# Sixteen copies of a key table in device memory, and a broadcast whose partitions read different copies

## What was changed

`key_rows` becomes a table of sixteen equal copies. In the first stage SyncE issues the store of the keys sixteen times, once for each copy, ahead of the stores of `breaks_rows`, and waits for 27 stores where it waited for 12. In the third stage the load of `key_b` reads copy p mod 16 for partition p, where all partitions read the same 1024 bytes. The number of loads, their size and their 128 packets of 1 KB stay.

```diff
-        key_rows = dram("key_rows", [TILES, P], u8)
+        COPIES = 16
+        key_rows = dram("key_rows", [COPIES, TILES, P], u8)
...
-                    sp.dma_start(key_rows.rearrange("(b p) f -> p b f", p=BROWS), keys_b[:, :, :]).then_inc(tabled, 16)
+                    for c in range(COPIES):
+                        sp.dma_start(key_rows[c].rearrange("(b p) f -> p b f", p=BROWS), keys_b[:, :, :]).then_inc(tabled, 16)
...
-                    sp.wait_ge(tabled, 12 * 16)
+                    sp.wait_ge(tabled, (11 + COPIES) * 16)
...
-                        sp.dma_start(key_b[a.slot][:, :], key_rows[ds(a.tiles(0), GT), :].rearrange(
-                            "t e -> (t e)").unsqueeze(0).to_broadcast([P, GT * P])).then_inc(key_in[a.slot], 16)
+                        sp.dma_start(key_b[a.slot][:, :], key_rows[:, ds(a.tiles(0), GT), :].rearrange(
+                            "c t e -> c (t e)").unsqueeze(0).to_broadcast([P // COPIES, COPIES, GT * P])).then_inc(
+                            key_in[a.slot], 16)
```

## The program it belongs to

```python
q = (h @ Wq).reshape(n, H, DK)
k = (h @ Wk).reshape(n, H, DK)
v = (h @ Wv).reshape(n, H, DK)
e = jnp.einsum('ehd,ehd->eh', k[src], q[dst]) / np.sqrt(DK).astype(np.float32)
m = jax.ops.segment_max(e, dst, num_segments=n)
ex = jnp.exp(e - m[dst])
z = jax.ops.segment_sum(ex, dst, num_segments=n)
attn = ex / z[dst]
a = jax.ops.segment_sum(attn[:, :, None] * v[src], dst, num_segments=n)
o = a.reshape(n, DM) @ Wo
x = _layernorm(h + o, ln1_g, ln1_b)
f = jax.nn.relu(x @ W1 + b1) @ W2 + b2
return _layernorm(x + f, ln2_g, ln2_b)      # and outside: layernorm(x + this)
```

## The kernel as it stood

| what | value |
|---|---|
| time, median of 3 runs (lowest to highest) | 2575.88 us (2575.72 to 2580.92) |
| the profiled execution: its time, its span | 2573.34 us, 2571.6 us |
| busy over the span: TensorE, VectorE, ScalarE, GpSimd | 2201.6 (86%), 2245.4 (87%), 1664.5 (65%), 1518.9 us (59%) |
| stretch 900 to 1200 us, busy of 300 us: TensorE, VectorE, ScalarE, GpSimd | 276.00, 284.69, 281.55, 211.75 us |
| the same stretch: busy share of the 16 DMA engines, rate | 0.99, 369 GB/s |
| packets of DMA over the span; of them under 512 bytes | 250503; 36808 |
| load of `key_b`, 105 times: issue to landing, min, median, max | 3.2, 7.7, 8.8 us |

### Profiler output for the unedited kernel

How to read it: one execution, slowest core, us unless ns; L and a number is a source line. 1 busy time by engine, 2 the same in 40 slices (tenths; PEclk the granted TensorE clock), 3 DMA queues, 4 the chain that set the end, 5 groups by cost and what they waited for, 6 DMA issues and landing times. The chain is left out here.

```text
span 2571.6 us, 40296 instructions
## 1 busy us (share of the span) xinstructions
PE 2201.6 (86%) x7863; PEld 1304.4 (51%) x7863; DVE 2245.4 (87%) x4092; ACT 1664.5 (65%) x6103; POOL 1518.9 (59%) x1612
## 2 busy tenths in 40 slices
PE   3999999689989999999999999999976577788775
PEld 2887888545444444444444444444533344444443
DVE  6998777499999999999999999999965598888897
ACT  1333333179999999999999999999980133333333
POOL 2111111277767677676677777677730588888886
PEclk9999999889999999999999999999995799999999
DMA  5554545499999999999999999999952433333332
GB/s 143 179 187 175 200 180 198 154 388 388 379 361 370 370 369 363 368 383 368 367 372 360 381 366 369 363 365 382 368 193 75 124 119 116 117 124 124 124 119 75
DMA packets 250503, 676.61 MB, mean 263 GB/s; under 512 B 36808, under 2 KB 66805, under 8 KB 250379
## 3 DMA queue, kind: packets, MB, share of 16 engines
q0 software_dynamic: 145488, 498.99, 52.1%
q1 hardware_dynamic: 104891, 176.50, 20.3%
HBM read 590.23 MB, written 111.37 MB: 273 GB/s over the span
## 5 line engine op out<-in xcount | busy, mean ns | idle before, releaser
L1035 ACT ACTIVATE wv<-kv,zm 128x64 f32<-128x64 f32 x5040 | 1225.3, 338 | 11.9
L994 POOL DMA_INDIRECT kv<-kv_rows,idx x840 | 884.6, 1053 | 365.3 <-issue 228.5
L1115 PE MATMUL twin<-wv,pick 128*128 128x512 f32 x1260 | 646.4, 621 | 87.3 <-ACT wv L1035 82.9
L1172 DVE TENSOR_TENSOR prod<-kv,twin 128x1024 f32<-128x1024 f32 x420 | 509.4, 1213 | 62.1 <-DMA kv<-kv_rows,idx 46.8
L1188 DVE TENSOR_REDUCE score<-prod 128x16 f32<-128x1024 f32 x420 | 508.6, 1211 | 10.9
L1085 PE MATMUL twin<-q_pair,expand 128*128 128x512 f32 x840 | 407.3, 485 | 29.4 <-DMA q_pair<-q_pairs,idx 25.2
L1115 PEld LDWEIGHTS twin<-wv,pick 128*128 128x128 f32 x1260 | 211.4, 189 | 309.2 <-ACT wv L1035 210.8
L1086 PE MATMUL twin<-q_pair,expand 128*128 128x512 f32 x840 | 335.5, 399 | 0.0
L564 POOL DMA_INDIRECT row_of<-starts_rows,tile_i x49 | 49.1, 1001 | 402.4 <-DVE tile_f L485 402.4
L1085 PEld LDWEIGHTS twin<-q_pair,expand 128*128 128x128 f32 x840 | 161.4, 192 | 139.1 <-issue 119.7
L1115 PE MATMUL twin<-wv_dve_tiles,pick 128*128 128x512 f32 x420 | 218.2, 602 | 0.0
(11 more groups left out here) (226 smaller groups left out, 3517.2 us busy)
## 6 DMA issues: line engine op xcount, KB each, us to landing
parts<-part_sb SPq DMA_DIRECT2D x105, 264.0 KB, 6.1
kv_rows<-kv_out SPq DMA_DIRECT2D x49, 512.0 KB, 2.7
q_pairs<-q_split SPq DMA_DIRECT2D x49, 512.0 KB, 3.8
key_b<-key_rows SPq DMA_DIRECT2D x105, 128.0 KB, 7.7
kv<-kv_rows,idx POOLq DMA_INDIRECT x840, 11.8
xt<-in_x_dram SPq DMA_DIRECT2D x49, 256.0 KB, 3.7
q_rows<-q_out SPq DMA_DIRECT2D x49, 256.0 KB, 2.6
x_one<-in_x_dram SPq DMA_DIRECT2D x49, 256.0 KB
```

Of the source, the lines that this page charges most:

```text
L994: g.indirect_dma_start(out=kv[a.slot][:, n, :], out_offset=None, in_=kv_rows[:, :], in_offset=bass.IndirectOffsetOnAxis(ap=idx[a.slot][:, ...
L1035: last = act.activation(wv[n][:, cols], kv[b.slot][:, n, DM + h * DK:DM + (h + 1) * DK], ACT.Copy, scale=zm[b.slot][:, n, h:h + 1])
L1115: pe.matmul(SUMS[b.half][:, :], pick[b.half][:, n, :], wv[n][:, :], start=n == 0, stop=n == GT - 1).then_inc(sums_done, 1)
L1172: v.tensor_tensor(out=prod[q % 2][:, :].rearrange("p (t d) -> p t d", t=2), in0=kv[c.slot][:, 2 * q:2 * q + 2, 0:DM], in1=EXPANDED[q % 2][ ...
```

## Forecast, written ahead of the run

The prediction took the edge stage to be bound by full DMA engines, with VectorE close to full. 2575.9 us plus 18 for stores less 2 for faster key reads gave 2592 us, with 2581 to 2602 us for 8 times in 10.

## Timing with the edit

New time over old: 1.0248, so slower.

The kernel after takes 2641.77 us (median of 10 runs) beside 2578.45 us of the kernel before: a ratio of 1.0248, with a 95% interval of 1.0193 to 1.0303. It is slower by some 63 us; 2592 us had been forecast. Some executions ran at a lower clock (0.952 to 0.958 where the others had 0.964 to 0.970) and took some 40 us longer, so the ratios leave out those over 1.5% above the fastest, and the one kernel with half such runs is compared by its profiled execution. The profiled execution of the kernel after took 2641.27 us with a span of 2639.5 us, 67.9 us more than the span before. The profiled execution of the kernel before, 2573.34 us, lies 5 us under that kernel's median, so what it gives for a stage can differ from the medians by as much.

The account below looks back on a forecast made before the run.

Parts of the forecast that it names:

- nothing in the edge stage waits for the keys, so their load can at most give something back: Edge stage: keys are asked for two groups ahead, so faster key reads only give room for the gathers, 2 us.
- the sum: Edge stage: key packets from 56 to 46 ns, 128 on 16 engines, free 8 us over 105 groups; 2 us shows.
- a key packet at about 56 ns shows no slow service of one kilobyte read 128 times, so copies give about 2 us: Edge stage key loads: about 56 ns is expected for 1 KB, so faster reads would save only 2 us.
- fifteen more stores at 0.84 to 1.53 us, taken as 1.2 us, 18 us in all: First stage, SyncE's queue: fifteen more stores of 840 packets delay the next stage's first load by 18 us.
- the lower bound of 0.84 us: First stage: least time for one store of 840 packets by packet time, 12.6 us for fifteen.
- The bound of 16 ns: First stage: packet time on 16 engines, from 15.7 us for 987 packets, used for the least store time.
- The strongest way to the other side: Edge stage: one-kilobyte reads slow the gathers; copies save 24 us, giving 2570 us; chance of any faster result 0.10.

## Looking back

### Why the prediction was wrong

**Main cause.** The change wrote the source of the key load as 8 x 16 rows (the slowest dimension is 8) where it had been 128 rows. By the count of its semaphore packets, that put the load's 128 packets on 8 of the 16 DMA engines, 16 packets on each, where 16 engines had 8 each. Uneven engines cost most of the 56.5 us by which the edge stage, the one that walks the 105 groups, became longer. The fifteen more stores in the first stage took the other 11.5 us. The proof is a pair of kernels that keep one table, so that every partition reads the same kilobyte: with the source written as 16 x 8 rows the kernel took 2593.29 us and its edge stage 1439.7 us, written as 8 x 16 rows 2636.5 us and 1486.0 us. Written as 4 x 32 rows it took 2703.96 us (one run) and 1552.7 us. With sixteen copies stored and read, but as 16 x 8 rows, the kernel took 2598.56 us in place of 2641.77 us.

**Why uneven engines cost so much here.** In the edge stage of the kernel before the 16 engines are 99% busy, 89% of their time with the gathers, so the gathers must use all of them. With 8 x 16 rows the 8 engines of the load get 8 packets a group more than an even split gives. In that kernel a key packet took 55.6 ns, so they have 8 x 55.6 ns x 105 groups = 47 us more to do; the measured difference to 16 x 8 rows is 46.3 us. With 4 x 32 rows it is 24 x 50.4 ns x 105 = 127 us, and 113 us were measured. A key packet took 62.7 ns with 16 x 8 rows, so a fullest engine's keys can also be compared outright: 16 x 55.6 ns less 8 x 62.7 ns, 105 times, is 41 us, and 32 x 50.4 ns less 8 x 62.7 ns is 117 us. So such a sum gives the size and not the last 10 us. The gathers show it: from issue to landing a gather took 11.9 us before, 12.7 us with 16 x 8 rows, 14.0 us with 8 x 16 and 15.4 us with 4 x 32. VectorE's wait for them in 1000 us went from 28.0 us before to 61.4 us in the kernel after.

The trace doesn't name the engine of a packet, so the uneven queues are inferred: from the counts of semaphore packets (16, 8 and 4 of them), from the packets under way at once while the first load ran (4 for most of its time with 4 x 32 rows, at most 9 with 8 x 16 rows and up to 14 with 16 x 8 rows of one table), from the size of the sums above, and from the mean share of the engines, which falls as the stage grows longer: 99.1% with 16 x 8 rows, 97.5% with 8 x 16 and 95.2% with 4 x 32. Idle engines are only part of it. The stage with 8 x 16 rows takes 0.44 us a group longer than with 16 x 8, which is 7.0 us of engine time on 16 engines. 3.7 us of that are idle time and 4.4 us longer gathers, less 1.1 us on the queue of the keys. The gathers' packets of 4 KB took 174.5, 178.3 and 183.2 ns on average with 16 x 8, 8 x 16 and 4 x 32 rows, with medians of 161, 160 and 159 ns: a few became much longer. Whether those are packets behind the keys on a full engine isn't shown.

The Trainium skill states the rule, in "DMA: Bandwidth & Descriptors", section "Why a DMA increments its semaphore by 16 and not by 1": a copy runs on the largest number of engines up to 16 that divides the slowest dimension of both access patterns, and for a load that SyncE issues each engine used posts one increment. By that rule 8 rows against 128 partitions give 8 engines, 16 give 16 and 4 give 4. The 8, 16 and 4 semaphore packets counted here agree.

**The edge stage's 56.5 us, split.** The form in three dimensions (rows in two dimensions and their bytes in the third) costs 17.0 us, by 16 x 8 rows against 128 rows with one table, 8 engines in place of 16 cost 46.3 us (8 x 16 against 16 x 8 rows of one table), and sixteen places in memory in place of one give back 6.8 us (1479.2 us in the kernel after against 1486.0 us with 8 x 16 rows of one table). The three are differences along one chain of kernels, so they sum to 56.5 us by construction, and each rests on single profiled executions. The medians of whole launches, with 11.5 us taken off for the stores of the copies, give costs of 14.9 and 43.2 us and a gain of 6.2 us, 52 us together.

**Step: nothing in the edge stage waits for the keys, so their load can at most give something back.** This is the step that failed. That nothing waits for the keys stayed true: no engine waits for them in the 1000 us looked at. But the sum counted the packets and went on with "128 packets on 16 engines", taken from the kernel before, without asking whether the new access pattern is dealt out to as many engines. In its place the runs showed that a transfer that nobody waits for cost 56.5 us in the edge stage, by what it did to the engines that the gathers need; the sum had -2 us there. The forecast was +16 us and the result +63 us.

**Step: a key packet at about 56 ns shows no slow service of one kilobyte read 128 times, so copies give about 2 us.** The reading missed, and its price was small. The 56 ns came from the mean of a whole queue, 58 ns, which mixes packets of 4, 528, 1024 and 2112 bytes (9, 29, 62 and 86 ns). The key packets alone took 62.3 ns on average, with a median of 46 ns and 8.9% of them over 100 ns. With the copies the median stayed and that tail was gone: 49.4 ns on average, 0.5% over 100 ns. Part of it went by the form, since with one table in 8 x 16 rows they took 55.6 ns. In two pairs of kernels of like form the copies shortened the edge stage by 6.8 us (8 engines) and 4.2 us (16 engines: 1439.7 to 1435.5 us), each from single profiled executions. The medians of launches, less the stores' 11.5 us, give 6.2 us for both pairs, while the four runs of one kernel (8 x 16 rows, one table) spread over 8 us. So a gain of some 6 us is likely, and its size isn't firm.

**Step: fifteen more stores at 0.84 to 1.53 us, taken as 1.2 us, 18 us in all.** The place was right: the second stage began 11.5 us later, and with the stores alone and the old load 11.6 us later. The size was too large. It was 0.77 us a store, below even the lower bound of 0.84 us. From 33 to 41 us of the kernel after nearly all packets are of such stores:

```profile
DMA packets 8722, 1.11 MB, mean 138 GB/s; under 512 B 8721, under 2 KB 8721, under 8 KB 8721
...
q1 hardware_dynamic: 8721, 1.10, 94.8%
```

That is 16 x 8 us x 0.948 / 8721 = 13.9 ns a packet. The bound of 16 ns had been read from a stretch in which 132 of the 987 packets had 528 bytes. In the kernel before the 840 packets of the one key store took 14.1 ns on average and those of 528 bytes 38.7 ns, so the pace of the large ones doesn't carry over. The bound had also put a store on 16 engines, but fifteen more stores brought 225 more packets of 4 bytes, 15 each: 840 x 14.1 ns on 15 engines is 0.79 us.

**The strongest way to the other side** was that reads crowding one place slow the gathers, and that copies would free 24 us. The crowding showed in the tail of the key packets, but the copies gave only 4 to 7 us of the stage back, so if it slows the gathers, then by no more than that.

**Left open.** Why the form in three dimensions costs 17.0 us (14.9 us by the medians) even on 16 engines. Its issue takes 579 ns on SyncE for 338 ns, and its gathers' packets of 4 KB 174.5 ns for 172.1 ns. With the engines 99% busy in both kernels and the gathers at 89%, 1.4% longer gather packets come to some 18 us over the stage, so the time lies in them. Whether the longer issue makes them longer, or another assignment of partitions to engines, was not tried.

### What to carry to other kernels

When a change rewrites an access pattern, ask first how many DMA engines the new pattern is dealt to: count the semaphore packets per load. A plain sign in this case was the time from issue to landing: the profile gave one for the key load in every kernel where 16 such packets were counted (7.7 to 7.8 us), and none in the three with 8 or 4. The engines' share while the load is alone told 4 engines from more, but not 8 from 16. Where the engines are full, a small load on half of them costs about what the fuller half has to do more, though nobody waits for the load itself. To spread a broadcast over copies, put a dimension of 16 outermost (16 x 8, not 8 x 16), and look first at the durations of the load's own packets, the tail beside the median, not at a queue's mean. Here the copies were worth 4 to 7 us of 2578 and storing them cost 11.5 us, so even on 16 engines the kernel with copies took 2598.56 us and was slower than the one before.

### What the runs showed of the hardware that was not expected

- The same bytes to the same partitions, written as 128, 16 x 8, 8 x 16 or 4 x 32 rows, gave edge stages of 1422.7, 1439.7, 1486.0 and 1552.7 us.
- An issue on SyncE took 338 ns with 128 rows and 574 to 648 ns with any of the forms in three dimensions.
- 128 reads of one kilobyte took 62.3, 58.5 and 62.7 ns a packet on average in three kernels with the load on 16 engines, 55.6 ns on 8 and 50.4 ns on 4; reads at sixteen places took 48.3 to 49.4 ns. The median was 46 ns each time, and the share over 100 ns fell from 7 to 9% on 16 engines to 3.6% on 8, 1.3% on 4 and 0.5% with sixteen places.
- Stores of 128-byte rows went at 13.9 ns a packet and 138 GB/s with the engines at 95%, each with 15 packets of 4 bytes where the loads of 128 partitions had 16.
